# Sine units behind the folded products of chunks 0 and 1, and fewer idle matmuls in the prologue

### What is the reference?

```python
coords = bits(ids) * 2 - 1                        # 16 bits
x = sin(30 * (coords @ w1.T + b1))                # layer 0 of the sine network, 64 wide
x = sin(30 * (x @ w2.T + b2))                     # layer 1
x = sin(30 * (x @ w3.T + b3))                     # layer 2
h = (x @ wo.T + bo) * impulse * (ids != 0)        # 256 wide

u = layernorm(h); n = rmsnorm(u, w_mix)
g, v, d = n @ Wg.T + bg, n @ Wv.T + bv, n @ Wd.T + bd
s_t = (0.001 + 0.998 * sigmoid(d)) * s_(t-1) + sigmoid(g) * tanh(v)
u2 = u + s; n = rmsnorm(u2, w_ffn)
h = h + u2 + (silu(n @ W_gate.T) * (n @ W_up.T)) @ W_out.T

y = quantize(layernorm(h) @ f_w1 + f_b1)          # multiples of 1/256
h = h + quantize(pwl_gelu(y) @ f_w2 + f_b2)
```

### Which lines change?

Five of the twelve units stay ahead of the mixer of chunk 0. Units 5 to 7 go behind chunk 0's folded products, units 8 to 10 behind chunk 1's, and unit 11 behind chunk 1's `t4` transposes. Chunk 0's gate stage has none left. Evictions, reductions and sines move too: four of the last six sines run between the evictions of F1 and the copy that gives chunk 2 its sines (`take_sines`) with them. Of the idle matmuls, the runs of 8 and 6 in the prologue are gone, the first run has 9 in place of 7, the one ahead of the scales 1 in place of 2, the one behind the first scan 3 in place of 4, and the one behind `t4` is gone. DVE prepares the bits of pairs 2 and 3 later, and the embedding is centred ahead of the third unit's reduction. The second half of the folded weights is evicted behind the sine of unit 4. The split of `w2` into a high and a low part goes from iteration 1's mixer and F1 into its gate stage. Staging tiles move, and the turns lie elsewhere.

```diff
-WARM = (7, 2, 2, 2, 4, 8, 6)
-UNITS = (0, 0), (0, 1), (1, 0), (2, 0), (0, 2), (0, 3), (1, 1), (1, 2), (1, 3), (2, 1), (2, 2), (2, 3)
-EARLY = 6
+WARM = (9, 1, 1, 3)
+UNITS = (0, 0), (0, 1), (1, 0), (2, 0), (0, 2), (1, 1), (1, 2), (0, 3), (1, 3), (2, 1), (2, 2), (2, 3)
+EARLY, MID = 5, 8
...
@@ TensorE
                         sine_product(0)
                         sine_product(1)
-                        keep_warm(trb[1], WARM[5])
                         sine_product(2)
...
                         fold_transpose()
-                        keep_warm(trb[1], WARM[6])
-                        for n in range(3, EARLY):
-                            sine_product(n)
+                        sine_product(3)
+                        sine_product(4)
                         fold_weights(0)
...
                     for f in range(FS):
                         gate_up(i, first, f)
-                        if first == 1:
-                            sine_product(EARLY + f)
...
+                if first == 0:
+                    for n in range(EARLY, MID):
+                        if n > EARLY:
+                            wait(pe, gvd_th, i, n - EARLY + 2)
+                        sine_product(n)
...
                 if first == 1:
+                    for n in range(MID, MID + 3):
+                        wait(pe, gvd_th, i, n - MID + 3)
+                        sine_product(n)
                     wait(pe, h3_rdy, i - 1, 2)
                     keep_warm(rowb[1], WARM[2], sines3[:, 0])
...
                 if first == 1:
-                    keep_warm(rowb[1], WARM[3], sines3[:, 0])
+                    wait(pe, gvd_th, i, NG)
+                    sine_product(MID + 3)
...
                 if first == 0:
-                    keep_warm(trb[1], WARM[4], sines3[:, 0])
+                    pe.wait_ge(s_tok_t, EARLY + 1)
+                    keep_warm(trb[1], WARM[3], sines3[:, 0])
@@ ScalarE
                         if first == 1:
-                            if f:
-                                sine(EARLY + f - 1)
-                            if f < FS:
-                                turns_of(EARLY + f)
+                            if f in (1, 2):
+                                sine(EARLY + f)
                             if f == 3:
                                 scaled_hi(2, "w1", st_w1, wf1, None, QUANT)
+                            if f == 4:
+                                scaled_hi(3, "w2", st_w2, wf2, None, 1.0)
...
                 if first == 0:
+                    for n in range(EARLY, MID):
+                        turns_of(n)
                     scaled_hi(0, "gu", st_gu, wgu, 1, norm_w[:, 1, 1:2])
                     scaled_hi(1, "out", st_out, wout, None, 0.5)
-                    act.wait_ge(s_tok_y, EARLY)
-                    take_sines(i + 1, 1 - parity, pair_)
                 if first == 1:
-                    scaled_hi(3, "w2", st_w2, wf2, None, 1.0)
+                    for n in range(MID, MID + 3):
+                        turns_of(n)
+                    sine(MID)
...
                 if active(first, 1):
                     hi_parts(i - 1, t4_mm, xtb, t4_hi)
+                if first == 1:
+                    turns_of(MID + 3)
...
+                if first == 0:
+                    sine(EARLY)
+                    act.wait_ge(s_tok_y, 4)
+                    take_sines(i + 1, 1 - parity, pair_)
                 for b in range(FF):
...
+                    if first == 1:
+                        if b < 3:
+                            sine(MID + 1 + b)
+                        elif b == 3:
+                            take_sines(i + 1, 1 - parity, pair_ if parity == 0 else (pair_ + 1) % NPAIR)
@@ DVE
-                        if first == 1:
-                            reduce(EARLY + f)
-                            if f in (3, 4):
-                                half_lo(4, st_w1, wf1, QUANT, f - 3)
+                        if first == 1 and f in (3, 4):
+                            half_lo(4, st_w1, wf1, QUANT, f - 3)
+                        if first == 1 and f == FS - 1:
+                            half_lo(5, st_w2, wf2, 1.0, 0)
+                            half_lo(5, st_w2, wf2, 1.0, 1)
...
                     stats(lambda t: h3[:, 1 - parity, t], st3, mv3, c, st3_rdy, mv3_rdy)
+                    if first == 1:
+                        reduce(MID)
...
                 if first == 0:
                     split_lo(1, st_gu, wgu, 1)
+                    reduce(EARLY)
                 if first == 1:
-                    for half in range(2):
-                        half_lo(5, st_w2, wf2, 1.0, half)
+                    for n in range(MID + 1, len(UNITS)):
+                        reduce(n)
...
                     lo_parts(i, t3_hi, xta, t3_lo)
+                if first == 0:
+                    reduce(EARLY + 1)
+                    reduce(EARLY + 2)
```

More of the change, by code:

```diff
@@ L104, in tower @@
         st_gu = arena[:, 11776:14848]
-        st_w1 = arena[:, 14848:16896]
+        st_w1 = place["num"]
         assert used == 18944 and 5 * 1024 + 2048 + 3072 == 10240
[L108 to L111, removed]
+        turns = place["grid"][:, 4 * CH:7 * CH].rearrange("p (j n) -> p j n", n=CH)
+        whole = place["grid"][:, 7 * CH:8 * CH]
         wt = sb("sine_weights", [P, 3 * P])
@@ L121, in tower @@
         sw = sb("sw", [P, RA, CH])
+        bits_f = sw[0:2 * BITS, 0:NPAIR]
+        bits_i = bits_f.rearrange("p j n -> p (j n)").bitcast(I32)
         ffn = sb("ffn", [P, FF, CH], F32R)
-        st_w2 = sb("st_w2", [P, FF * D])[:]
+        st_w2 = place["h3"]
         def pair(name, blocks, width):
@@ L298, in unit_bank @@
         def unit_bank(n):
-            return mmb[n % 4] if n < EARLY else trb[1]
+            return (mmb[0], mmb[1], mmb[2], mmb[3], mmb[0], trb[1], mmb[2], mmb[3], mmb[2], mmb[3], mmb[0], mmb[1])[n]
         fold_bank = mmb[2:4]
@@ L445, in sine_product @@
                     src = sines3[:, j]
-                if n >= 4:
-                    pe.wait_ge(s_tok_t, n - 3 if n < EARLY else n)
+                if n == 4:
+                    pe.wait_ge(s_tok_t, 1)
                 pe.matmul(unit_bank(n)[:], (wt1, wt2, wt3)[layer], src, start=True, stop=True).then_inc(s_tok_mm, 1)
@@ L571, in body @@
                         pe.wait_ge(s_wlo_v, 2 * KD)
+                        pe.wait_ge(s_tok_t, MID)
                     for f in range(FS):
                         gate_up(i, first, f)
-                        if first == 1:
-                            sine_product(EARLY + f)
                         if f == 2:
@@ L610, in body @@
                     wait(pe, ffn_rdy, i - 2, FP)
-                    if first == 2:
-                        pe.wait_ge(s_wlo_v, 4 * KD)
                     for t in range(NT - 1):
@@ L639, in body @@
                         pe.wait_ge(s_wlo_v, 3 * KD)
+                        pe.wait_ge(s_tok_t, len(UNITS))
                 for b in range(FF):
@@ L662, in scaled_hi, with folded_hi @@
                 ins.then_inc(s_whi, 1)
-            def folded_hi():
-                for half in range(2):
[L667 to L671, removed]
+            def folded_hi(half):
+                act.wait_ge(s_fold, half + 1)
+                cols = slice(half * GW, (half + 1) * GW)
+                for part in range(2):
+                    nc.scalar.activation(wc_main[part * HID:(part + 1) * HID, cols], fold_bank[half][0:HID, 0:GW], ACT.Copy)
+                nc.scalar.activation(wc_rest[:, cols], fold_bank[half][:, 0:GW], ACT.Copy).then_inc(s_wchi, 1)
             def take_sines(c, parity, pair_):
@@ L730, in _ @@
             sine(0)
+            sine(1)
             turns_of(2)
-            sine(1)
             sine(2)
@@ L736, in _ @@
             sine(3)
-            turns_of(5)
             def body(i, first, pair_):
@@ L764, in body @@
                         if first == 1:
-                            if f:
-                                sine(EARLY + f - 1)
-                            if f < FS:
-                                turns_of(EARLY + f)
+                            if f in (1, 2):
+                                sine(EARLY + f)
                             if f == 3:
                                 scaled_hi(2, "w1", st_w1, wf1, None, QUANT)
+                            if f == 4:
+                                scaled_hi(3, "w2", st_w2, wf2, None, 1.0)
                         if f == 0 and active(first, 0):
                             take_embedding()
-                        if f == (FS if first == 1 else 2) and active(first, 0):
+                        if f == 2 and first != 1 and active(first, 0):
                             take_sines(i + 1, 1 - parity, pair_ if parity == 0 else (pair_ + 1) % NPAIR)
@@ L780, in body @@
                     take_embedding()
+                    folded_hi(0)
                     sine(4)
-                    folded_hi()
-                    sine(5)
+                    folded_hi(1)
```

(26 more changed lines are left out.)

### Where does the old version spend its time?

How to read it: one execution, slowest core, us unless ns; L and a number is a source line. 1 busy time by engine, 2 the same in 40 slices (tenths; PEclk the granted TensorE clock), 3 DMA queues, 4 the chain that set the end, 5 groups by cost and what they waited for, 6 DMA issues and landing times.

```text
span 501.5 us, 7007 instructions
## 1 busy us (share of the span) xinstructions
PE 471.8 (94%) x2336; PEld 393.1 (78%) x2336; DVE 384.2 (77%) x626; ACT 311.2 (62%) x479; POOL 119.2 (24%) x150
## 2 busy tenths in 40 slices
PE   7867999799999999999999999999999999999965
PEld 5544778578898889888888889888988898789754
DVE  5375667859988797789787989688887977885585
ACT  2385455499248944697449844993489446950692
POOL 1063140222422052206121412223220622000000
PEclk9887999899999999999999999999999999999969
DMA  7600000000001000100010000100010001000101
GB/s 232 241 1 1 1 1 0 0 2 1 1 1 43 2 0 1 42 0 0 0 42 0 0 0 0 42 0 0 0 42 0 0 0 42 0 1 2 42 0 43
DMA packets 7860, 10.35 MB, mean 21 GB/s; under 512 B 735, under 2 KB 6946, under 8 KB 7842
## 3 DMA queue, kind: packets, MB, share of 16 engines
q1 hardware_dynamic: 7842, 10.12, 6.1%
HBM read 5.93 MB, written 4.19 MB: 20 GB/s over the span
## 4 chain that ended last, share of the span: by engine, by line
PE 70%; DVE 11%; ACT 6%; issue 4%; POOL 3%; POOLq 0%; DVEq 0%; ACTq 0%
PE bank L498 40%; PE bank L514 17%; DVE arena L1001 3%; PE bank L525 3%; DVE st L965 2%; PE bank L453 2%; POOL rstd L409 2%; PE bank L491 2%; PE bank L628 2%; DVE arena L1007 2%; ACT arena L822 2%; PE bank L431 2%; DVE arena L1042 1%; ACT arena L698 1%; ACT arena L689 1%
## 5 line engine op out<-in xcount | busy, mean ns | idle before, releaser
L514 PE MATMUL bank<-wout,sw 128*128 128x256 f32 x384 | 85.5, 379 | 0.0
L514 PEld LDWEIGHTS bank<-wout,sw 128*128 128x128 f32 x384 | 72.4, 190 | 10.2 <-issue 0.5
L498 PE MATMUL bank<-xt_a_hi,wgu_hi 128*128 128x512 f32 x192 | 79.2, 412 | 0.8 <-issue 0.4
L498 PE MATMUL bank<-xt_a_lo,wgu_hi 128*128 128x512 f32 x192 | 74.9, 390 | 0.0
L498 PE MATMUL bank<-xt_a_hi,wgu_lo 128*128 128x512 f32 x192 | 74.8, 390 | 0.0
L932 DVE TENSOR_TENSOR arena<-arena 128x1024 f32<-128x1024 f32 x32 | 39.9, 1247 | 27.0 <-ACT arena L698 27.0
L525 PE MATMUL bank<-wf_hi,ffn 128*128 128x256 f32 x224 | 54.1, 283 | 0.0
L525 PE MATMUL bank<-wf_lo,ffn 128*128 128x256 f32 x224 | 53.3, 279 | 0.0
L498 PE MATMUL bank<-xt_b_hi,wf_hi 128*128 128x512 f32 x128 | 51.2, 400 | 0.0
L498 PE MATMUL bank<-xt_b_hi,wf_lo 128*128 128x512 f32 x128 | 50.5, 395 | 0.0
L498 PE MATMUL bank<-xt_b_lo,wf_hi 128*128 128x512 f32 x128 | 50.5, 395 | 0.0
(11 more groups left out here) (122 smaller groups left out, 913.5 us busy)
## 6 DMA issues: line engine op xcount, KB each, us to landing
out<-arena SPq DMA_DIRECT2D x7, 512.0 KB, 2.9
arena<-w_gu SPq DMA_DIRECT2D x1, 1536.0 KB, 8.4
arena<-f_w SPq DMA_DIRECT2D x1, 1024.0 KB, 12.2
st_w<-f_w SPq DMA_DIRECT2D x1, 1024.0 KB, 14.0
arena<-w_gvd SPq DMA_DIRECT2D x1, 768.0 KB, 4.8
arena<-w_out SPq DMA_DIRECT2D x1, 768.0 KB, 10.1
out<-arena SPq DMA_DIRECT2D x2, 256.0 KB, 2.1
arena<-ids SPq DMA_DIRECT2D x2, 128.0 KB, 3.3
```

What stands on the lines that cost most here:

```text
L498: mm = pe.matmul(dst, lhs, rhs, start=n == 0, stop=n == len(terms) - 1)
L514: mm = pe.matmul(dst, sw[:, a, rows_], wout[0][:, f, :], start=f == 0 and t % 2 == 0, stop=f == FS - 1 and t % 2 == 1, skip_group_check=True)
```

### How fast was the old version?

| | |
|---|---|
| time, median of 3 | 503.09 us (503.03 to 503.78) |
| profiled execution, its own time | 503.27 us |
| span of that execution | 501.5 us |
| mean granted TensorE clock | 0.973 |
| PE busy | 471.8 us (94%) |
| DVE busy | 384.2 us (77%) |
| ACT busy | 311.2 us (62%) |
| POOL busy | 119.2 us (24%) |
| chain that ended last | PE 70%, DVE 11%, ACT 6%, issue 4%, POOL 3% |

### What was predicted before the run?

Limits were the chain of sines in the prologue, TensorE in chunk 0's gate stage and ScalarE in its F1. The sum 503.1 - 3 - 5.2 + 2.5 = 497.4 became a forecast of 497.2 us, between 493.8 and 500.3.

### What happened to the run time?

Run time stayed within half a per cent, up by 0.45%.

The changed kernel took 504.99 us in the median of 14 runs (504.01 to 507.04), the kernel before 503.06 us (501.12 to 503.78). The ratio is 1.0045, with a 95% interval of 1.0032 to 1.0057: slower by 0.45%. The profiled execution of the changed kernel took 505.72 us, its span was 503.9 us, and its mean granted clock 0.971. PE was busy for 469.7 us, 2.1 us less than before, in a span 2.4 us longer.

The account below looks back on a forecast made before the run.

Parts of the forecast that it names:

- Units behind chunk 0's folded products: Behind chunk 0's folded products TensorE waits for the scans, so units moved there were claimed to be free.
- The prologue: Before the mixer: without idle matmuls ahead of the next products, up to 5 us shorter; 3 us taken.
- The warning: In the prologue, an emptier TensorE may be granted its lower clock; the weights' fold would then partly give the gain back.
- The gate stage: Chunk 0's gate stage: moving out six units of 0.86 us each on the chain of waits takes away 5.2 us.
- The third norm: Behind chunk 1's folded products: DVE about 1.8 us later, made up by full-clock transposes and fewer idle matmuls: 0.
- F1: Chunk 0's F1 stage: three sines and a copy, 0.63 us each, ahead of ScalarE's eviction cost 2.5 us.
- its rival: Lower clock takes the prologue's 3 us, third norm exposes 1.8 us, F1 costs 4 us: 503.7 us; slower, chance 0.05.

### Why was the prediction wrong?

The main cause of the measured slowdown is TensorE's clock: with four more idle matmuls at one place, which keep the clock up, the changed kernel took 499.67 us in place of 504.99, against 503.06 us of the kernel before. The change left TensorE with too little to do at that place and in the prologue, it ran at its 1.2 GHz level on the path behind each, and that took back more than the moved units gave.

By the traces, cut at the same stages, the prediction's sum and the result differ by 8.1 us: 2.0 us less gain in the prologue, 3.2 us ahead of chunk 0's gate stage and 1.6 us in it, 1.6 us in the next chunk's gate stage, and 0.3 us the other way in all the rest. The forecast itself stood 0.2 us below its sum.

**Units behind chunk 0's folded products, forecast as free: the step that failed.** The prediction put this move at nothing, because TensorE waits there for the scans anyway. It left out what the units and the shorter run of idle matmuls behind them do to the clock and to the wait that follows, the one for the normed rows of the gate stage. In the kernel before, TensorE had stood for 3.5 us, its clock was at 0.50 from 42 to 46 us, and its four idle matmuls (L431) lasted 5.5 us, mostly at the lower level, so that they ended just as those rows were ready. From its chain of waits, with the transposes of the scan in front and those of the normed rows behind, and then a window of it, where the number behind the last bracket is the granted clock:

```profile
41.94 1.97 PE bank L628 x8
43.91 5.27 PE bank L431 x8
49.18 0.97 PE bank L491 x8
```

```profile
42.00:46.00 4.00, 4.00 (x11) 2.71 (x12) 2.83 (x4) 2.19 (x9) 0.00 (x0) 0.50 0.00 0
```

In the changed kernel the sine units fill that wait, the clock is at 1.00 from 40 to 46 us, and three idle matmuls are over after 2.7 us. TensorE then stands for 4.0 us, the granted clock falls to 0.50, and the transposes of the normed rows (`t3`) take 2.0 us in place of 1.0, the embedding 3.4 in place of 1.7, and the first 48 gate matmuls 12.8 us in place of 11.1. With seven idle matmuls in place of three, and nothing else changed, the kernel took 499.67 us in place of 504.99, TensorE stood for 0.3 us, and transposes, embedding and gate stage were all fast. So this one step cost 3.2 us ahead of the gate stage, where the forecast had nothing, and most of what the gate stage's gain fell short. By the medians (14 and four runs) it is 5.3 of the 7.8 us by which the forecast of 497.2 us was missed; the traces place 4.9 us there, 3.1 ahead of the gate stage and 1.8 in it, while a start that was 1.6 us later and a second gate stage that was 1.6 us shorter, neither of them edited, cancel. One idle matmul was also taken out here; at the full clock seven took 6.2 us, so by estimate that one is 0.9 us of the 4.0, and most of the rest comes from idle matmuls and first transposes that take less time at the higher clock. That it is the units that keep the clock up there is read from the traces; no run moved them alone. The Trainium skill (TensorE: Matmul & The Clock Gate, HAM oscillation) describes the same pattern, a wait between bursts after which the next burst starts at the lower clock; the trace agrees, with 4.03 us of nothing to do and a granted clock of 0.50 behind.

**The prologue, forecast at 3 us of gain.** The prediction took two runs of idle matmuls for a delay of up to 5 us and took 3 us of it. The scales of the first products were ready 1.0 us earlier. The warning was there, that an emptier TensorE may be granted its lower clock, but it was priced too low: the products of units 2, 3 and 4 took 2.1 us, twice their time at the full clock. The idle matmuls were also judged by their length in one execution. Their 3.75 and 2.76 us were mostly at the lower level; at the full clock they take 2.05 and 1.50 us and hold the next product up by 0.12 us at most. Put back into the changed kernel, beside the seven idle matmuls told above, they brought it from 499.67 to 496.52 us, and between two traces that start alike the scales were spread 4.1 us earlier. Taken out of the kernel before, alone, they made it slower, 505.03 us against 502.92; its traced execution does not show where, so there the clock is argued and not shown. So this part of the change had the wrong sign. What gains in the changed prologue may be its other edits, the embedding centred earlier and the bits prepared later, or only the difference between executions told at the end; they were not tried alone.

**The gate stage, forecast at 5.2 us of gain.** Right in mechanism and in size wherever the clock holds: the stage takes 27.3 us in place of 32.7 with idle matmuls up to the transposes ahead of it, a gain of 5.4 us. The changed kernel got 3.6 us, as its stage started at the lower level.

**The third norm, forecast as made up for.** The delay was forecast at 1.8 us and is about 2.0 us: the norm starts 7.4 us behind the last output matmul, where it was 5.4 us. Faster transposes did not repay it: TensorE waited 2.6 us for the norm and ran them at the lower level, in 1.88 us, as it had in the kernel before (1.95 us). One sine unit of 1.91 us in place of two idle matmuls of 2.75 us did repay part, and the squares of the norm ahead of the next gate stage, ScalarE's first work in F1's stretch, start 0.75 us later than before, counted from the end of the output matmuls. So 0.75 us was exposed where the forecast had 0. With unit 8 reduced behind the scan's inputs the kernel took 502.29 us, and with this and the seven idle matmuls 496.70 us. The idle matmuls ahead of these transposes are also one in place of two, which the list of changes leaves out.

**F1, forecast at 2.5 us of cost.** The size was too large. From the first of those squares to the next gate stage the changed kernel took 14.80 us where it was 13.25, so 1.55 us. With the last three moved sines cut to 8 of 512 columns, the rest left out, that way became 1.2 us shorter. The two errors, 0.75 us too little at the norm and 0.95 us too much here, nearly cancel, and that the stretch as a whole came out at 2.3 us, near the 2.5 us of the sum, is luck. In the trace of the changed kernel the gate stage behind it also started at the lower level and took 1.6 us more, behind a wait of 1.3 us. With the idle matmuls ahead of the first gate stage the same code and a like wait left that stage at full speed, so this is a loss of some executions and no fixed price of the moved sines. How often it falls in the 14 runs is open.

The slower outcome stood in the prediction as its rival, with a low clock in the prologue and an exposed third norm, but at a chance of 0.05, and without the gap ahead of chunk 0's gate stage.

### What carries over to other kernels?

When work moves into a stretch where TensorE has little to do, go through what TensorE does from there up to its next long stage, at both clock levels: idle matmuls that just fill a gap at the lower level last half as long at the full one and leave a gap. Here four had lasted 5.5 us, and it took seven to fill 6.2 us. An idle matmul ahead of a stage on the path is worth what the stage gains from the clock, and it costs something only if it ends behind the input it stands in front of: the prologue's runs held their product back by 2.3 us at the lower level and by 0.12 us at the full one. A wait that one engine takes for moved work should stand behind all that this engine could already do.

### What did the runs show of the hardware that was not expected?

The granted clock in the profile can read 1.00 while TensorE runs at half speed. In the changed kernel it is 1.00 from 10 to 20 us, yet unit 2's product of 512 columns takes 2.08 us. In an execution of the changed kernel with seven idle matmuls ahead of `t3` and unit 8 reduced later, the same product also takes 2.08 us and the record says 0.50; with the prologue's idle matmuls put back it takes 1.02 us. Here are that window of the changed kernel, and one of the kernel whose record says 0.50 (the number behind the last bracket):

```profile
10.00:20.00 10.00, 6.56 (x9) 1.91 (x9) 5.92 (x16) 3.75 (x6) 0.00 (x0) 1.00 1.05 383
```

```profile
10.00:14.00 4.00, 2.43 (x4) 0.84 (x4) 2.40 (x7) 1.32 (x2) 0.00 (x0) 0.50 1.02 394
```

The Trainium skill (TensorE: Matmul & The Clock Gate, Seeing it yourself) warns that this record can be unreliable; the traces agree. The duration of a matmul of known shape decides.

The first two sine products, behind the same nine idle matmuls and at nearly the same time, took 3.75 us in some executions and 2.15 us in others. The changed kernel with seven idle matmuls ahead of `t3` was traced with the former, and the one that also reduces unit 8 later with the latter. The code of their prologues is the same, but the embedding matmuls of chunk 0 took 3.62 us in the first and 2.29 us in the second, and the scales were spread at 30.93 and 27.87 us. The runs of the changed kernel fall in two groups as well: three of the 14, the traced one among them, list a mean granted clock of 0.971 and are the slowest (505.72 to 507.04 us), and eleven list 0.953 to 0.957 (504.01 to 505.46 us). So, by estimate, two medians of four runs each can differ by over a microsecond without any edit, and the lengths of single stretches say more of an edit than the totals.

A wait of a given length did not decide the clock behind it. Ahead of the `t4` transposes TensorE stood for 2.6 to 2.8 us in six of the eight traces; behind it the eight transposes took 1.88 to 1.95 us, the lower level, in three, 1.37 us in one, and 1.09 us, the full clock, in two. The two with unit 8 reduced later waited 1.4 us there and had the full clock both times.
